# Gated slot attention with a post-norm feed-forward: scans that read PSUM, a new order of the projections, and other ends

**Trace summary.** The page is one execution under the profiler, slowest core; times in us unless marked ns, Lnnn a source line. Parts: engine busy times, 40 slices in busy tenths (PEclk is TensorE's granted clock), DMA queues, the critical chain, the costliest instruction groups (busy, mean ns, idle before and its releaser), DMA issues.

```text
span 1421.4 us, 24101 instructions
## 1 busy us (share of the span) xinstructions
PE 1364.1 (96%) x9476; PEld 1170.5 (82%) x9476; DVE 1073.5 (76%) x1849; ACT 386.8 (27%) x793; POOL 468.5 (33%) x387
## 2 busy tenths in 40 slices
PE   7899999998999999998999999998899999999888
PEld 5788888886888888887788888887788888888666
DVE  5687777778787777777787777778778777778867
ACT  4222222223132212222322222123222122221346
POOL 2233222325332322235332223324333322233345
PEclk9899999999999999999999999999899999999999
DMA  5123323343232332342432332333333232333333
GB/s 215 49 86 89 84 66 97 105 126 134 83 101 78 104 90 72 86 149 76 152 107 67 88 91 90 103 113 90 119 112 104 69 98 67 103 119 82 105 119 118
DMA packets 117757, 142.33 MB, mean 100 GB/s; under 512 B 13072, under 2 KB 70032, under 8 KB 115472
## 3 DMA queue, kind: packets, MB, share of 16 engines
q1 hardware_dynamic: 115056, 136.11, 32.0%
q10 hardware_dynamic: 2592, 4.72, 0.9%
HBM read 90.70 MB, written 50.07 MB: 99 GB/s over the span
## 4 chain that ended last, share of the span: by engine, by line
PE 85%; DVE 8%; DMA 3%; issue 1%; SPq 1%; ACT 1%; POOL 1%; POOLq 0%; ACTq 0%; DVEq 0%
PE bank_t L1067 14%; PE bank_kg L1067 12%; PE bank_qv L1067 11%; PE bank_kg L1085 5%; PE bank_wo L1357 5%; PE bank_qv L1085 4%; PE bank_qv L1088 4%; PE bank_qv L1087 4%; PE bank_kg L1088 4%; PE bank_a L1117 4%; PE bank_kg L1087 4%; PE bank_c L1322 3%; PE bank_wo L1237 2%; PE bank_wo L1335 2%; DVE cumsT L862 2%; PE bank_wo L1241 1%
## 5 line engine op out<-in xcount | busy, mean ns | idle before, releaser
L564 POOL TENSOR_TENSOR rms<-var,minus_half 128x4 f32<-128x4 f32 x64 | 65.8, 1028 | 521.7 <-DVE var L1046 521.7
L727 ACT ACTIVATE prob<-prob 128x256 f32<-128x256 f32 x64 | 26.8, 418 | 638.3 <-DVE prob L1001 638.3
L1067 PE MATMUL bank_t<-wo_hi,oT 128*128 128x512 f32 x504 | 180.5, 420 | 0.7 <-DVE oT L786 0.7
L1085 PE MATMUL bank_kg<-hs_hi,w_hi 128*128 128x256 f32 x496 | 145.5, 293 | 0.0
L512 POOL TENSOR_TENSOR qT<-rope_a,rope_b 128x512 f32<-128x512 f32 x64 | 83.2, 1300 | 181.4 <-DVE rope_b L814 181.4
L1085 PE MATMUL bank_qv<-hs_hi,w_hi 128*128 128x256 f32 x496 | 141.2, 285 | 0.7 <-issue 0.7
L1087 PE MATMUL bank_qv<-hs_lo,w_hi 128*128 128x256 f32 x496 | 139.5, 281 | 0.0
L1088 PE MATMUL bank_qv<-hs_hi,w_lo 128*128 128x256 f32 x496 | 139.3, 281 | 0.0
L1088 PE MATMUL bank_kg<-hs_hi,w_lo 128*128 128x256 f32 x496 | 138.7, 280 | 0.0
L1087 PE MATMUL bank_kg<-hs_lo,w_hi 128*128 128x256 f32 x496 | 138.6, 279 | 0.0
L518 POOL TENSOR_TENSOR kT<-rope_a,rope_b 128x512 f32<-128x512 f32 x64 | 83.1, 1299 | 138.3 <-DVE rope_b L814 138.3
(11 more groups left out here) (220 smaller groups left out, 3462.0 us busy)
## 6 DMA issues: line engine op xcount, KB each, us to landing
w_raw<-w_groups SPq DMA_DIRECT2D x16, 1024.0 KB, 7.1
x_scratch<-part SPq DMA_DIRECT2D x64, 256.0 KB, 2.0
hs_raw<-hs_cols SPq DMA_DIRECT2D x63, 256.0 KB, 3.5
o_scratch<-o_turning SPq DMA_DIRECT2D x252, 64.0 KB, 1.8
o_turning<-o_scratch SPq DMA_DIRECT2D x63, 256.0 KB, 3.0
k_scratch<-k_blocks SPq DMA_DIRECT2D x192, 64.0 KB, 1.8
kv<-k_scratch SPq DMA_DIRECT2D x48, 256.0 KB, 2.8
part<-x_scratch SPq DMA_DIRECT2D x48, 256.0 KB, 3.3
```

The lines of the kernel that those rows point to most:

```text
L564: pool.tensor_tensor(rms[:, :], var[:, :], minus_half[:, :], ALU.pow).then_inc(rms_made, 1)
L1067: mm = pe.matmul(dst, x, y, start=start and n == 0, stop=stop and n == 2, **kw)
L1085: pe.matmul(out_cols, w_hi[m][:, w_cols], hi, start=k == 0 and x == 0, stop=False, skip_group_check=True)
```

**Old kernel.**

| what | value |
|---|---|
| median of 3 runs | 1420.9 us |
| profiled execution: its own time, its span | 1423.49 us, 1421.4 us |
| TensorE (PE) busy | 1364.1 us, 96% |
| VectorE (DVE) busy | 1073.5 us, 76% |
| ScalarE (ACT) busy | 386.8 us, 27% |
| GpSimd (POOL) busy | 468.5 us, 33% |
| share of the chain that ended last: PE, DVE, DMA | 85%, 8%, 3% |
| mean granted clock of TensorE | 0.979 |
| TensorE's waits for okT (L1264) | 4.9 us, 3 times, longest 2.0 us |
| TensorE's first wait, for the first weights (L1159) | 6.7 us |

**Computes.**

```python
q, k = rope(hs @ Wq.T), rope(hs @ Wk.T);  v, g = hs @ Wv.T, hs @ Wg.T      # per head, 128 columns
s   = clip(hs @ Ws1.T @ Ws2.T + bs2, -32, 32)                               # per head, 64 slots
z   = cumlogsumexp(s, over tokens); es = exp(s); enz = exp(-z)
A   = where(causal, q @ k.T * scale, 0)
ok  = enz * (A @ es)
qv  = softmax(ok)
W2  = where(causal, (qv * enz) @ es.T, 0)
o   = W2 @ v
o_g = o * rsqrt(mean(o*o) + EPS) * g_norm_weight * silu(g)
x1  = layernorm(x + o_g @ Wo.T)
out = layernorm(x1 + x1 @ (ffn_w * scale[:, None]).T + ffn_bias)
```

**Patch.**

- The scan over the exponentials reads the transposed exponentials from PSUM (esT_acc) and not from its copy in SBUF. TensorE waits for the scans before it writes that bank again.
- GpSimd makes a low part of 2048 columns in four instructions of 512. The low part of the next WQ is made by DVE alone, in two halves.
- On TensorE the K projection stands directly behind the Q projection; then come okT, the V projection, the transposes of okT with the slot logits, and G.
- On DVE the mask of W2 stands ahead of the low part of the output (oT). The scaling of okT stands behind the turn of the output's blocks.
- At the start the two low-rank products are done together, the V projection of chunk 2 is done ahead of step 1 in another bank, WG's low parts are made ahead of step 1, and the rotation of the second K stands earlier.
- At the end the turned output of the last but one step is rounded, split and projected behind the output product of the last step, and the feed-forward of chunk 1 stands ahead of that projection.

The diff, cut to its core (a line of "..." stands for what is left out):

```diff
...
@@ -518,11 +518,13 @@
-    def low_part(m, n, made, begin=0):
+    def low_part(m, n, made):
         pool.wait_ge(w_hi_made, n)
-        cols = slice(begin, KT * F)
-        pool.tensor_tensor(w_lo[m][:, cols], w_raw[SLOT[m]][:, cols], w_hi[m][:, cols].bitcast(F32),
-                           ALU.subtract).then_inc(made, 1)
+        for k in range(KT):
+            cols = slice(F * k, F * k + F)
+            piece = pool.tensor_tensor(w_lo[m][:, cols], w_raw[SLOT[m]][:, cols], w_hi[m][:, cols].bitcast(F32),
+                                       ALU.subtract)
+        piece.then_inc(made, 1)
@@ -534,15 +536,17 @@
         pool.wait_ge(wf_hi_made, 1)
-        pool.tensor_tensor(wf_lo[:, :], w_raw[1][:, :], wf_hi[:, :].bitcast(F32), ALU.subtract
-                           ).then_inc(wf_lo_made, 1)
+        for k in range(KT):
+            cols = slice(D * k, D * k + D)
+            piece = pool.tensor_tensor(wf_lo[:, cols], w_raw[1][:, cols], wf_hi[:, cols].bitcast(F32), ALU.subtract)
+        piece.then_inc(wf_lo_made, 1)
...
     k_sum(1)
+    hs_split(3)
     k_sum(2)
-    hs_split(3)
     hs_split(4)
...
@@ -658,18 +661,18 @@
     ws2_hi(0, H)
-    u_hi(1)
+    u_hi(2, 2)
     act.wait_ge(ws1_in, 16)
...
     first_hi(WG)
-    u_hi(2)
     hs_split(3)
+    from_bank(all_v(0), per_block(bank_qv[:, :]), v_mm, 1, v_made)
+    hs_split(4)
     exp_s(0, 1)
-    from_bank(all_v(0), per_block(bank_qv[:, :]), v_mm, 1, v_made)
     act.wait_ge(g_mm, 1)
...
     from_bank(esT[0][:, :], esT_acc, esT_mm, 1, esT_made)
-    hs_split(4)
+    from_bank(all_v(1), per_block(bank_c[:, :]), v_mm, 2, v_made)
     ws2_hi(H, GROUPS * H)
...
@@ -738,28 +746,22 @@
             exp_s((c + 1) % 2, n)
-            from_bank(all_v((c + 1) % 2), per_block(bank_qv[:, :]), v_mm, n, v_made)
-        if c == 3 and not last:
+            if i > 1:
+                from_bank(all_v((c + 1) % 2), per_block(bank_qv[:, :]), v_mm, n, v_made)
+        if c == 3 and left and not last:
             round_oT()
-        if last and c == 1:
-            act.wait_ge(k_mm, i + 2)
-            w_split(WK, next_raw_in(WK, g))
         if last and c == 2:
...
             tick(0, 0)
-        if c % 2 and i + 4 <= STEPS and not last:
+        if c % 2 and i + 4 <= STEPS:
             hs_split(i + 4)
...
             from_bank(esT[(c + 1) % 2][:, :], esT_acc, esT_mm, n, esT_made)
-        else:
-            tick(3, 3)
         if c < 3 or last:
             round_oT()
-        if c % 2 and i + 4 <= STEPS and last:
-            hs_split(i + 4)
         if last and c == 2:
@@ -771,6 +773,8 @@
         act.activation(by_parity(w2_and_sq[:, :]), paired(1), ACT.Square).then_inc(o_squared, 1)
+        if not left:
+            round_oT()
@@ -827,9 +831,12 @@
-    def low_part(m, n, made, end):
+    def low_half(m, n, made, half):
         dve.wait_ge(w_hi_made, n)
-        minus_hi(w_lo[m][:, 0:end], w_raw[SLOT[m]][:, 0:end], w_hi[m][:, 0:end]).then_inc(made, 1)
+        cols = slice(KT * F // 2 * half, KT * F // 2 * (half + 1))
+        part_made = minus_hi(w_lo[m][:, cols], w_raw[SLOT[m]][:, cols], w_hi[m][:, cols])
+        if half:
+            part_made.then_inc(made, 1)
@@ -859,7 +866,7 @@
             cols = slice(P * r, P * r + P)
-            dve.tensor_tensor_scan(cumsT[slot][:, cols], ones[:, :], esT[slot][:, cols], initial, ALU.mult, ALU.add
+            dve.tensor_tensor_scan(cumsT[slot][:, cols], ones[:, :], esT_acc[:, cols], initial, ALU.mult, ALU.add
                                    ).then_inc(cumsT_made, 1)
@@ -906,20 +913,19 @@
     rotate_q(2, bank_a, q_summed, 1)
-    u_lo(1)
-    first_lo(WV, 1, 2)
+    first_lo(WV, 1, 4)
     rotate_k(1, bank_kg, q_summed, 2)
+    u_lo(2, 2)
     ws2_lo(0, H, 2)
-    u_lo(2)
+    rotate_k(2, bank_c, k_summed, 1)
     clip(1)
-    first_lo(WV, 2, 4)
     dve.wait_ge(ws1_hi_made, 1)
     minus_hi(ws1_of(1), ws1_tiles(), ws1_of(0)).then_inc(ws1_lo_made, 1)
-    rotate_k(2, bank_c, k_summed, 1)
     sum_es(0, 1, True)
+    make_gate(0, 1)
     invert_sums(0, 1)
-    make_gate(0, 1)
     mask_a(1)
+    first_lo(WG)
...
@@ -983,16 +990,16 @@
             x1T_split(0, 0)
-        dve.wait_ge(okT_mm, i)
-        dve.scalar_tensor_tensor(okT, okT_acc, SCALE, enzT[:, :], ALU.mult, ALU.mult).then_inc(ok_scaled, 1)
-        if i > 1 and o_late(c, last):
+        if i > 1 and o_late(i, c, last):
             turn_blocks(i - 1)
...
             wo_low_half(g, 0)
+        if last and c == 1:
+            low_half(WQ, g * 4 + 1, wq_lo_made, 0)
+        dve.wait_ge(okT_mm, i)
+        dve.scalar_tensor_tensor(okT, okT_acc, SCALE, enzT[:, :], ALU.mult, ALU.mult).then_inc(ok_scaled, 1)
         if has_low_rank(i):
             u_lo(i + 3, 2)
-        if i == 1:
-            first_lo(WG, 0, 2)
         if i + 2 <= STEPS:
@@ -1009,14 +1016,12 @@
                                  ).then_inc(eps_scaled, 1)
-        if c == 3 and not last:
+        if c == 3 and left and not last:
             lo(per_block(oT_lo), turned_blocks(oT_raw), per_block(oT_hi), oT_hi_made, i - 1, oT_lo_made)
-        if i == 1:
-            first_lo(WG, 2, 4)
         if c == 1 and b == 0:
             wo_low_half(g, 1)
-        if last and c == 1 and left:
-            low_part(WQ, g * 4 + 1, wq_lo_made, KT * F // 2)
+        if last and c == 1:
+            low_half(WQ, g * 4 + 1, wq_lo_made, 1)
         if left == 1:
@@ -1025,17 +1030,15 @@
             sum_es((c + 1) % 2, n, c == CB - 1)
-        else:
-            tick(3, 3)
+        mask_w2(i)
         if i > 1 and (c < 3 or last):
             lo(per_block(oT_lo), turned_blocks(oT_raw), per_block(oT_hi), oT_hi_made, i - 1, oT_lo_made)
-        mask_w2(i)
         if left:
...
         else:
+            tick(3, 3)
             x1T_split(2, 2)
-            add_part(STEPS - 1, bank_t)
...
@@ -1097,6 +1103,8 @@
         pe.wait_ge(es_made, n)
+        if n > 1:
+            pe.wait_ge(cumsT_made, 2 * (n - 1))
         for r in range(2):
...
@@ -1165,12 +1173,11 @@
     pe.wait_ge(ws1_in, 16)
-    low_rank(hs_first)
+    low_rank(hs_first, 0)
+    low_rank(hs_raw[1], 1)
     pe.wait_ge(const_in, 16)
...
     first_project(WV, bank_qv).then_inc(v_mm, 1)
-    pe.wait_ge(u_hi_made, 2)
-    low_rank(hs_raw[1])
     pe.wait_ge(ws2_made, 3)
@@ -1179,6 +1186,9 @@
     scores(1)
+    pe.wait_ge(k_turned, 2)
+    pe.wait_ge(first_lo_made, KT * WV + KT)
+    project(WV, bank_c, 2).then_inc(v_mm, 1)
@@ -1212,10 +1222,19 @@
                 pe.wait_ge(w_hi_made, g * 4 + 1)
-                pe.wait_ge(wq_lo_made, g * 2 + 2)
+                pe.wait_ge(wq_lo_made, g + 1)
             if i == 1:
...
             project_turned(WQ, i + 2, bank_qv).then_inc(q_mm, 1)
+            pe.wait_ge(gate_made, i)
+            if i == 1:
+                pe.wait_ge(k_turned, 2)
+            if last and c == 2:
+                pe.wait_ge(w_hi_made, g * 4 + 2)
+                pe.wait_ge(wk_lo_made, g + 1)
+            if i == 1:
+                pe.wait_ge(first_lo_made, KT * WK + KT)
+            project_turned(WK, i + 2, bank_kg).then_inc(k_mm, 1)
         if has_low_rank(i):
@@ -1245,17 +1264,16 @@
             turn_x1(1, 1)
-        if i + 2 <= STEPS:
-
-            pe.wait_ge(gate_made, i)
-            if i == 1:
-                pe.wait_ge(k_turned, 2)
-            if last and c == 2:
-                pe.wait_ge(w_hi_made, g * 4 + 2)
-                pe.wait_ge(wk_lo_made, g + 1)
-            if i == 1:
-                pe.wait_ge(first_lo_made, KT * WK + KT)
-            project_turned(WK, i + 2, bank_kg).then_inc(k_mm, 1)
+        if left:
+            if i + 2 <= STEPS:
+                pe.wait_ge(q_turned, i + 2)
+            else:
+                pe.wait_ge(v_made, i)
+            if last and c == CB - 1:
+                pe.wait_ge(w_hi_made, g * 4 + 3)
+                pe.wait_ge(wv_lo_made, g + 1)
+            if i > 1:
+                project(WV, bank_qv, n).then_inc(v_mm, 1)
@@ -1273,16 +1291,6 @@
-            if i + 2 <= STEPS:
-                pe.wait_ge(q_turned, i + 2)
-            else:
-                pe.wait_ge(v_made, i)
-            if last and c == CB - 1:
-                pe.wait_ge(w_hi_made, g * 4 + 3)
-                pe.wait_ge(wv_lo_made, g + 1)
-            if i == 1:
-                pe.wait_ge(first_lo_made, KT * WV + KT)
-            project(WV, bank_qv, n).then_inc(v_mm, 1)
         def project_out():
...
@@ -1343,12 +1353,13 @@
             pe.wait_ge(esT_made, n)
+            pe.wait_ge(cumsT_made, 2 * n)
             for r in range(2):
...
             mm.then_inc(s1_mm, 1)
+        elif left:
+            project_out()
         else:
-            project_out()
-        if not left:
             turn_x1(2, 2)
@@ -1357,7 +1368,9 @@
         mm.then_inc(o_mm, 1)
-        if has_state(c):
+        if not left:
+            ffn(1, 1)
+        if has_state(c) or not left:
             project_out()
@@ -1365,15 +1378,14 @@
     all_steps_in_line(step)
-    ffn(1, 1)
     pe.wait_ge(o_gated_made, STEPS)
```

(38 more changed lines are left out.)

**Outcome.** Run time went down by 3.5%.

The changed kernel takes 1371.43 us (median of 4 runs, 1369.95 to 1372.78); the kernel before took 1420.66 us beside it. The ratio is 0.9651 with an interval of [0.9633, 0.9669].

The account below looks back on a forecast made before the run. TensorE, busy for 96% of the span, was taken to bound the kernel, so only its waits could be won: 1420.9 - 20 - 5 - 5 - 2 + 2 = 1391 us, range 1384 to 1401.

Parts of the forecast that it names:

- TensorE's waits for the masked W2 tile: At group changes, 20 of 22.9 us won as scans read PSUM and the mask precedes the oT low part.
- the end: In the last step, the output's low part moves behind the output product, shortening waits before pT: 5 us won.
- the start: Around step 1, earlier WG low parts, earlier second key rotation and a gap-filling value projection win 5 us together.
- the waits for okT: TensorE's waits for okT total 4.9 us, of which 2 us were taken as won.
- new waits: In a group's last step the output projection waits longer for its low part, perhaps 1 us each; 2 us in all.
- The way to a slower kernel that the forecast named: Slack before pT is gone; each of 62 steps waits 0.7 us, 43 us more, giving 1434 us; chance of slower 0.03.

**Why the prediction was wrong.**

The direction and the places were right: every wait that was named fell. The size was wrong. From 1420.9 us the forecast took 20 us for TensorE's waits for the masked W2 tile, 5 for the end, 5 for the start and 2 for the waits for okT, and gave back 2 for new waits: 30 us. Measured were 49.2 us.

**The step that failed: each wait was priced at its own length, and the clock was put at nothing.** TensorE's granted clock fell to its lower level behind the longer waits, and in the profiled executions that cost nearly as much again. The kernel before lost 27.3 us of full-speed time in this way, the kernel after 3.4 us, and the waits themselves shrank by 25.6 us. The two together are 49.5 us of the 50.5 us between the two spans. The busy time says the same: the same 9476 matmuls took 1364.1 us before and 1339.3 us after. That the waits bring the clock down is shown by the kernel before with unused products in them: VectorE's scans took 5.2 us as before, the clock stayed at 1.00 at all three changes of group, and with 87 more products the kernel was 9.5 us faster (1408.55 against 1418.09 us). The profile before had shown the loss: a mean granted clock of 0.979 over 1421 us is 30 us, and it stood in the table.

**The changes of group: 18 us forecast (20 less 2), 30.8 measured.** Of these, 15.5 us are shorter waits and 15.3 us are clock. So the waits were sized about rightly, and the clock is what was missing. GpSimd's one instruction of 2048 columns held VectorE's next instruction that had both inputs in SBUF until it ended, and the mask of W2 stood behind that one. This was read rightly from the scans of 5.16 us. The forecast credited it first of all to the source in PSUM. Alone in the kernel before, that source gave 10 us, as the low part next in line was held instead (3.31 us). With the scans put back to SBUF in the kernel after the median stayed the same (1371.22 us); by the profiles they cost some 3 us there, and a clock that happened to lose 3.4 us less hid it. GpSimd's cut into pieces of 512 columns is the strongest part: 17 us alone (1400.85 against 1418.09 us), and 9 us slower without it (1380.74 us). The parts overlap, since the mask needs only one of them to be in time. The Trainium skill says in "SBUF — State Buffer", section "SBUF: two separate sides", that VectorE and GpSimd share a pair of SBUF ports as an exclusive lock, which a VectorE instruction with two SBUF inputs needs against a GpSimd instruction that reads SBUF, and that it is held for the whole instruction. By that rule the traces agree: the product with one input in PSUM took 0.41 us beside a running GpSimd instruction, and the scans took 5.16 us with both inputs in SBUF, 0.84 us with one in PSUM.

**The new waits there: 2 us subtracted, 5.8 measured** (7.4 us in three changes, of which 1.6 us were there before). The output's low part behind the mask made the output projection wait 1.4 us in the last step of each group, where 1 us had been forecast. A wait of 0.8 to 1.6 us for a copy of the states, behind a rounding of 1.91 us on ScalarE, was not foreseen. With both mended the kernel took 1363.61 us.

**The common steps: nothing forecast, 5.5 us measured.** The mask ahead of the low part alone won 3.6 us there. In the kernel before, these steps held short waits for the mask and the states, 2.1 us in all, and none is left. Besides, four common steps took 79.46 us, where they take 79.15 us now, and no listed wait explains that. The way to a slower kernel that the forecast named, that the later transposes of the slot logits would use up the slack ahead of pT, did not come about: VectorE still stands idle 1.15 us there in three steps of four, and in the fourth, where the slack is gone (0.64 us before), TensorE does not wait either. It was nearer than the forecast allowed. The new order of the projections is in fact worth about 5 us: with the old one the kernel took 1376.75 us.

**The start: 5 us forecast, 8.7 measured,** of which 6.8 are clock (8.5 us lost before, 1.7 after). The waits there shrank by 2.4 us only, so that the forecast of 5 us was too high by its own reckoning. With WG's low parts back in the first step alone the kernel took 1376.82 us, 5.4 us slower, with a wait of 6.4 us and 3.4 us of lost clock behind it.

**The end: 5 us forecast, 5.5 measured.** Most of the 2 us forecast for okT belong here too, since 2.9 of its 4.9 us lay in this stretch. TensorE's waits in it fell from 11.1 to 5.5 us, the one for pT from 5.0 to 0.5 us, and 1.7 us less clock was lost. The two do not add up to the 5.5 us, probably because the new order puts other products behind the reciprocal from which the stretch is counted; this was not followed up. The new place of the last but one output is worth 2 to 3 us of it at most (1373.82 us with the old place).

What stays open: why some waits of 2.2 to 3 us are followed by a fall of the clock and others are not, and how the 5.5 us of the common steps divide between the mask and the order of the projections: the one gave 3.6 us alone, putting the other back cost 3.3 us, so they overlap.

**What to carry to other kernels.**

When TensorE bounds a kernel, add up the waits and, apart from them, the time lost to a lower granted clock (one minus the mean clock, times the span), and find the waits that it follows: here a wait of 4.4 us was followed by 1.7 us of lost clock, so removing it was worth about 6 us, by estimate. Keep GpSimd's instructions short where VectorE has work with both inputs in SBUF that others wait for, and put the product that TensorE waits for ahead of the one that it does not. Before crediting one part of a change that has several cures for the same wait, take that part out alone.

**What was not expected of the hardware.**

- The time of one program spreads with its clock. In the 40 runs of the kernel before, beside the experiments, the slower ones had the lower clock with few exceptions (correlation -0.92): the time went from 1409.46 us at a mean granted clock of 0.992 to 1423.43 us at 0.981 and 1423.19 us at 0.978; the kernel after spread over 2.8 us at 0.997 to 0.999.
- Unused work made the kernel faster: 87 products more, 9.5 us less.
- In mid-run each of 16 waits of TensorE of over 3 us was followed by a fall of the clock, 14 of 19 waits of 2.2 to 3 us, and 6 of 63 waits of 1.2 to 1.8 us. Each fall cost 1.7 or 3.4 us.
- A VectorE instruction with both inputs in SBUF that is held by GpSimd is shown by the profile as running: the scans of 5.16 us and a product of 4 columns that took 1.91 us beside GpSimd's subtraction, against 0.16 us alone, count as busy time. So VectorE's busy time fell from 1073.5 to 1041.1 us although it does more work (three low parts of 1024 columns more).
